# Seven comparison matrices a group, and ring places packed into two words

## The diff under test

Each node tile keeps its first edge tile (four matrices a group). A second edge tile is given only to the node tiles that go on into one, at most three in a group, so a group has seven matrices. A group where more would go on falls to the general path, as other unsuitable inputs did. As the extra matrices belong to a node tile that is known only at run time, their output column is a register too. Ring places of the four firsts are packed into one 32-bit word, those of the three extras and their three columns into a second; TensorE loads two words a group instead of eight and takes them apart with shifts and masks. `window_tables` computes all this in more, small VectorE steps. VectorE's second comparison of a group covers three tiles instead of four.

In `wide_pass` the four one-bank product buffers become two of two banks, a group's product is announced once instead of by halves, both sums (`add_up`) come in the next step, and the edge gathers run six groups ahead instead of two, in the loop form (`phased`, six steps a turn) that `narrow_pass` has.

```diff
+FIRSTS, EXTRAS = T, 3
+WINDOWS = FIRSTS + EXTRAS
+PLACES = 4
...
+def taken_apart(nc, words):
+    bits = RING.bit_length() - 1
+    def digit(word, shift, size):
+        return nc.s_assert_within((word >> shift) & (size - 1), 0, size - 1,
+                                  skip_runtime_bounds_check_because="masked to that size")
+    return ([digit(words[0], n * bits, RING) for n in range(FIRSTS)]
+            + [digit(words[1], n * bits, RING) for n in range(EXTRAS)]
+            + [digit(words[1], EXTRAS * bits + 2 * n, T) for n in range(EXTRAS)])
...
 def window_tables(pr):
-        LAST = 16 + 4 * B
+        LAST = 31 + 4 * B * T
...
 def narrow_pass(pr, cv):
...
             def places(g):
                 _, at = nc.values_load_multi_w_load_instructions(
-                    pr.t_slot[0:1, bass.ds(g.n(0, 2 * T), 2 * T)], engines=[mybir.EngineType.PE], min_val=0,
-                    max_val=RING - 1, skip_runtime_bounds_check_because="they are numbers modulo RING")
-                return at
+                    pr.t_slot[0:1, bass.ds(g.n(0, PLACES), 2)], engines=[mybir.EngineType.PE], min_val=0,
+                    max_val=(1 << 21) - 1, skip_runtime_bounds_check_because="they are built from numbers of bounded size")
+                return taken_apart(nc, at)
...
-                    for w in range(2):
-                        n = 2 * t + w
-                        mm = pe.matmul(both, onehot[:, s, n, :], ring[:, bass.ds(at[n] * (C * fo), C * fo)],
-                                       start=False, stop=(w == 1), skip_group_check=True)
+                    pe.matmul(both, onehot[:, s, t, :], ring[:, bass.ds(at[t] * (C * fo), C * fo)],
+                              start=False, stop=False, skip_group_check=True)
                 if u == 1:
+                    wait(pe, s_onehot, g.n(0, 2) + 2)
+                    for n in range(FIRSTS, WINDOWS):
+                        mm = pe.matmul(product[s][:, bass.ds(at[n + EXTRAS] * (C * fo), C * fo)], onehot[:, s, n, :],
+                                       ring[:, bass.ds(at[n] * (C * fo), C * fo)],
+                                       start=False, stop=True, skip_group_check=True)
                     mm.then_inc(s_product.sem, 1)
...
 def wide_pass(pr, cv):
+    D = PHASES
...
-        product = [pr.ps(c, f"f_product{i}") for i in range(4)]
+        product = [pr.ps(c, f"f_product{i}", (P, T * fo)) for i in range(2)]
...
-                    for w in range(2):
-                        n = 2 * t + w
+                    for half in range(2):
+                        pe.matmul(to, onehot[:, s, t, :], ring[:, bass.ds(at[t] * (2 * fo) + half * fo, fo)],
+                                  start=False, stop=False, skip_group_check=True)
+                if u == 1:
+                    wait(pe, s_onehot, g.n(0, 2) + 2)
+                    for n in range(FIRSTS, WINDOWS):
+                        to = bank[:, bass.ds(at[n + EXTRAS] * fo, fo)]
                         for half in range(2):
                             mm = pe.matmul(to, onehot[:, s, n, :], ring[:, bass.ds(at[n] * (2 * fo) + half * fo, fo)],
-                                           start=False, stop=(w == 1 and half == 1))
-                mm.then_inc(s_product.sem, 1)
+                                           start=False, stop=True, skip_group_check=True)
+                    mm.then_inc(s_product.sem, 1)
```

More of the change, by code:

```diff
@@ L269, in window_tables @@
     with ExitStack() as c:
[L270 to L273, removed]
+        tile = pr.sb(c, "w_tile", [WB, B, T])
+        turn = pr.sb(c, "w_turn", [WB, B, EXTRAS, T])
+        inner = pr.sb(c, "w_inner", [WB, B, EXTRAS, T])
+        base = pr.sb(c, "w_base", [WB, B, WINDOWS])
+        end = pr.sb(c, "w_end", [WB, B, T])
+        tail = pr.sb(c, "w_tail", [WB, B, T])
         firsts = pr.sb(c, "w_firsts", [WB, J2])
         below = pr.sb(c, "w_below", [WB, J2])
[L276 to L280, removed]
-        bad_sum = pr.sb(c, "w_bad_sum", [WB, 1])
[L282 to L285, removed]
+        n_base = pr.sb(c, "w_n_base", [WB, B, T])
+        n_end = pr.sb(c, "w_n_end", [WB, B, T])
+        start = pr.sb(c, "w_start", [WB, B, WINDOWS])
+        goes_on = pr.sb(c, "w_goes_on", [WB, B, T])
+        before = pr.sb(c, "w_before", [WB, B, T + 1])
+        off = pr.sb(c, "w_off", [WB, B, T])
+        picked = pr.sb(c, "w_picked", [WB, B, EXTRAS, T])
+        picks = pr.sb(c, "w_picks", [WB, B, EXTRAS, T])
+        value = pr.sb(c, "w_value", [WB, B, T])
+        column_of = pr.sb(c, "w_column_of", [WB, B, EXTRAS])
+        bad = pr.sb(c, "w_bad", [WB, 4, B, T])
+        bad_sum = pr.sb(c, "w_bad_sum", [WB, 1])
+        at = pr.sb(c, "w_at", [WB, B, WINDOWS], I32)
+        ring_at = pr.sb(c, "w_ring_at", [WB, B, WINDOWS], I32)
+        word = pr.sb(c, "w_word", [WB, B, 2])
+        digit = pr.sb(c, "w_digit", [WB, B, WINDOWS])
+        slot = pr.sb(c, "w_slot", [WB, B, PLACES], I32)
+        got = pr.sb(c, "w_got", [WB, NW, P])
         p_first = pr.ps(c, "p_first")
@@ L303, in _ @@
             pool.wait_ge(s_d.sem, 16)
-            for n in range(2 * B):
+            for n in range(NW):
                 pool.indirect_dma_start(got[:, n, :], None, dst_dram,
-                                        bass.IndirectOffsetOnAxis(ap=column[:, n:n + 1], axis=0),
+                                        bass.IndirectOffsetOnAxis(ap=at[:, n // WINDOWS, n % WINDOWS:n % WINDOWS + 1],
+                                                                  axis=0),
                                         bounds_check=RB * P - 1, oob_is_err=False).then_inc(s_g.sem, 16)
@@ L326, in _ @@
             pe.matmul(p_bad[0:1, 0:1], bad_sum[:, :], pr.one_col[0:WB, :], start=True, stop=True).then_inc(s_pe.sem, 1)
-            pe.wait_ge(s_x.sem, 2 * B)
-            for n in range(2 * B):
+            pe.wait_ge(s_x.sem, NW)
+            for n in range(NW):
                 mm = pe.transpose(p_win[n // PER][:, (n % PER) * WB:(n % PER + 1) * WB], got[:, n, :],
@@ L351, in _ @@
             for b in range(B):
[L352 to L358, removed]
+                for t in range(T):
+                    for lim, num in ((base, n_base), (end, n_end)):
+                        step(v.tensor_scalar(below[:, :], firsts[:, :], lim[:, b, t:t + 1], None, ALU.is_lt))
+                        step(v.tensor_reduce(num[:, b, t:t + 1], below[:, :], mybir.AxisListType.X, ALU.add))
@@ L359, in _ @@
+            step(v.memset(bad[:, :, :, :], 0.0))
+            step(v.memset(before[:, :, :], 0.0))
+            step(v.tensor_scalar(start[:, :, first], n_base[:, :, :], -1.0, 0.0, ALU.add, ALU.max))
+            step(v.scalar_tensor_tensor(out=bad[:, 0, :, :], in0=start[:, :, first], scalar=2.0, in1=n_end[:, :, :],
                                         op0=ALU.add, op1=ALU.is_lt))
-            step(v.scalar_tensor_tensor(out=off[:, :], in0=tile[:, :], scalar=-0.5, in1=start[:, :],
+            step(v.scalar_tensor_tensor(out=goes_on[:, :, :], in0=start[:, :, first], scalar=2.0, in1=n_end[:, :, :],
+                                        op0=ALU.add, op1=ALU.is_le))
@@ L361, in _ @@
+            step(v.scalar_tensor_tensor(out=off[:, :, :], in0=tile[:, :, :], scalar=-0.5, in1=start[:, :, first],
                                         op0=ALU.mult, op1=ALU.add))
[L362 to L365, removed]
@@ L374, in _ @@
-            for n in range(2 * B):
-                v.tensor_scalar(got[:, n, :], got[:, n, :], base[:, n // 2:n // 2 + 1], None,
+            step(v.tensor_scalar(bad[:, 1, :, :], off[:, :, :], float(-BEHIND), None, ALU.is_lt))
+            step(v.tensor_scalar(bad[:, 2, :, :], off[:, :, :], float(AHEAD), None, ALU.is_gt))
+            for t in range(T):
+                step(v.tensor_tensor(before[:, :, t + 1], before[:, :, t], goes_on[:, :, t], ALU.add))
+            step(v.tensor_scalar(bad[:, 3, :, 0], before[:, :, T], float(EXTRAS), None, ALU.is_gt))
@@ new lines, in _ @@
+            step(v.tensor_reduce(bad_sum[:, :], bad[:, :, :, :], mybir.AxisListType.XYZ, ALU.add))
+            step(v.tensor_tensor(picked[:, :, :, :], over(before[:, :, 0:T]), turn[:, :, :, :], ALU.is_equal))
+            step(v.tensor_tensor(picked[:, :, :, :], picked[:, :, :, :], over(goes_on[:, :, :]), ALU.mult))
+            step(v.tensor_tensor(picks[:, :, :, :], picked[:, :, :, :], inner[:, :, :, :], ALU.mult))
+            step(v.tensor_reduce(column_of[:, :, :], picks[:, :, :, :], mybir.AxisListType.X, ALU.add))
@@ new lines, in _ @@
+            step(v.tensor_scalar(value[:, :, :], base[:, :, first], FAR, None, ALU.add))
+            step(v.tensor_tensor(picks[:, :, :, :], picked[:, :, :, :], over(value[:, :, :]), ALU.mult))
+            step(v.tensor_reduce(base[:, :, extra], picks[:, :, :, :], mybir.AxisListType.X, ALU.add))
+            step(v.tensor_scalar(base[:, :, extra], base[:, :, extra], -FAR, None, ALU.add))
+            final = start[:, :, T - 1:T]
```

(134 more changed lines are left out.)

231 lines of the change are left out of this document (118 added, 113 removed).

## The computation

```python
def _sage_conv(x, src, dst, Wl, bl, Wr):
    msg_sum = jax.ops.segment_sum(x[src], dst, num_segments=N_NODES)
    deg = jax.ops.segment_sum(jnp.ones_like(src, dtype=x.dtype), dst, num_segments=N_NODES)
    mean = msg_sum / jnp.maximum(deg, 1.0)[:, None]
    return mean @ Wl.T + bl + x @ Wr.T
...
x = layernorm(x + conv_a2(relu(conv_a1(x))))                     # widths 128 -> 128 -> 128
x = layernorm(x + conv_b3(relu(conv_b2(relu(conv_b1(x))))))      # widths 128 -> 256 -> 256 -> 128
```

## Baseline

| | before |
|---|---|
| median of 3 executions | 5175.99 us (5173.64 to 5176.17) |
| profiled execution, its own time | 5174.76 us |
| its span | 5173.0 us |
| TensorE matmul busy | 4927.8 us, 95%, 42202 instructions |
| VectorE busy | 3703.9 us, 72% |
| ScalarE busy | 2552.2 us, 49% |
| GpSimd busy | 2593.5 us, 50% |
| DMA | 1007.08 MB, mean 195 GB/s |

### Its profile

How to read it: one execution, slowest core, us unless ns; L and a number is a source line. 1 busy time by engine, 2 the same in 40 slices (tenths; PEclk the granted TensorE clock), 3 DMA queues, 4 the chain that set the end, 5 groups by cost and what they waited for, 6 DMA issues and landing times. The chain is left out here.

```text
span 5173.0 us, 156513 instructions
## 1 busy us (share of the span) xinstructions
PE 4927.8 (95%) x42202; PEld 4871.6 (94%) x42203; DVE 3703.9 (72%) x10002; ACT 2552.2 (49%) x7254; POOL 2593.5 (50%) x3143
## 2 busy tenths in 40 slices
PE   1899989999998999999899999999999899999999
PEld 0788889999998999999899999999999899999999
DVE  4678876888887999999666666666676455555555
ACT  0455547777774333333333333333332566666666
POOL 1788866666654444444332222222221666666664
PEclk9999999999998999999999999999999999999999
DMA  1677777888875656666555555555554677777776
GB/s 30 169 212 208 210 202 202 228 228 230 228 225 162 196 194 196 195 198 194 167 174 179 174 174 180 173 175 180 172 176 163 209 227 227 226 229 226 226 228 192
DMA packets 1247579, 1007.08 MB, mean 195 GB/s; under 512 B 70406, under 2 KB 1178275, under 8 KB 1247492
## 3 DMA queue, kind: packets, MB, share of 16 engines
q1 hardware_dynamic: 1171780, 825.23, 51.8%
q0 software_dynamic: 75712, 180.76, 11.7%
HBM read 645.58 MB, written 360.13 MB: 194 GB/s over the span
## 5 line engine op out<-in xcount | busy, mean ns | idle before, releaser
L1222 PE MATMUL f_product_b<-f_ring_b,f_onehot_b 128*128 x6272 | 997.4, 281 | 0.0
L1222 PEld LDWEIGHTS f_product_b<-f_ring_b,f_onehot_b 128*128 128x128 f32 x6272 | 856.5, 189 | 0.0
L789 PE MATMUL m_product_a<-m_ring_a,m_onehot_a 128*128 x4704 | 847.6, 291 | 0.0
L1278 ACT ACTIVATE f_ring_b<-f_e_product_b,t_rec_all 128x256 f32 (+1 forms) x784 | 328.9, 471 | 1009.8 <-PE f_e_product_b L1235 1009.8
L1216 PE MATMUL f_product_b<-b_r_all,f_t_hi_b 128*128 128x256 f32 x2352 | 723.7, 308 | 0.0
L1155 POOL TENSOR_TENSOR f_held_b<-ones_all 1x1 f32<-1x1 f32 x390 | 71.4, 183 | 1243.5 <-ACT f_e_idx_b L1260 1153.4
L1218 PE MATMUL f_product_b<-b_r_all,f_t_lo_b 128*128 128x256 f32 x2352 | 661.7, 281 | 0.0
L1217 PE MATMUL f_product_b<-b_r_all,f_t_hi_b 128*128 128x256 f32 x2352 | 660.4, 281 | 0.0
L789 PEld LDWEIGHTS m_product_a<-m_ring_a,m_onehot_a 128*128 128x128 f32 x4704 | 652.4, 192 | 0.0
L912 DVE TENSOR_TENSOR m_onehot_b<-iota_all,t_win_all 128x512 f32<-128x512 f32 x392 | 278.0, 710 | 500.4 <-PE m_product_b L789 500.4
L912 DVE TENSOR_TENSOR m_onehot_a<-iota_all,t_win_all 128x512 fp32r<-128x512 f32 (+1 forms) x784 | 537.7, 687 | 103.0 <-PE m_product_a L789 94.6
(11 more groups left out here) (196 smaller groups left out, 12406.0 us busy)
## 6 DMA issues: line engine op xcount, KB each, us to landing
g<-f_rows_out_b SPq DMA_DIRECT2D x392, 512.0 KB
f_rows_in_b<-g SPq DMA_DIRECT2D x196, 512.0 KB, 4.1
m_rows_in_b<-g SPq DMA_DIRECT2D x196, 512.0 KB
m_t_full_a<-in_x_flat_dram SPq DMA_DIRECT2D x196, 256.0 KB
h<-m_rows_out_a SPq DMA_DIRECT2D x196, 256.0 KB
m_rows_in_a<-h SPq DMA_DIRECT2D x196, 256.0 KB
m_res_in_a<-in_x_dram SPq DMA_DIRECT2D x196, 256.0 KB
x<-m_rows_out_a SPq DMA_DIRECT2D x196, 256.0 KB
```

Source lines behind the costliest of these rows:

```text
L789: mm = pe.matmul(both, onehot[:, s, n, :], ring[:, bass.ds(at[n] * (C * fo), C * fo)], start=False, stop=(w == 1), skip_group_check=True)
L1222: mm = pe.matmul(to, onehot[:, s, n, :], ring[:, bass.ds(at[n] * (2 * fo) + half * fo, fo)], start=False, stop=(w == 1 and half == 1))
```

## Timing with the edit

New time over old: 1.1076, so slower.

The kernel after the change takes 5732.47 us (median of 8 executions, 5731.93 to 5733.97), the kernel before 5176.08 us beside it. The ratio is 1.1076, with a 95% interval of 1.1064 to 1.1088: it is 10.8% slower, where 5042 us had been forecast.

A forecast was written before the change was run, and what follows sets the result against it. TensorE was taken to bound a2, b1, b2 and b3, with a1 partly waiting for its own sequencer. Savings of 206 us, less 60 for the sequencer and 12 for setup, gave 134 us less: 5042 us, range 4975 to 5120.

The forecast's parts named there:

- the sequencer's term: On TensorE's sequencer: taking out ten digits at 46 ns adds about 0.46 us a group, hidden except for 60 us in a1.
- the cover: Queued matmuls hide the sequencer's added work: 1.2 us in b2, about 0.84 in a2, about 1.3 in b3, nothing in a1.
- The strongest way to the slower side: Two or more register operations a digit, 0.92 us a group, 180 us in a1, b1 stalls: about 5200 us; chance of slower 0.11.
- A matmul taken off: On TensorE: fewer matmuls save 94 us in the wide passes, 88 in a2 and b3, about 24 in a1; together 206.
- The setup: Before the first pass: the longer setup costs about 12 us.
- The later sums: In the wide passes: taken as covered, at no cost; only the slower case had them stall b1.

## Afterwards

### Why the prediction was wrong

**The main cause.** The change made TensorE's own sequencer the slowest part in three of the five passes (a1, a2, b1) and, in part, in b2. The shifts and masks that take the ring places out of the packed words run there, one after the other, ahead of the matmuls that need them. With the seven ring places stored in words of their own, so that one load brings eight words in place of two, and everything else of the change left in (seven matrices, run-time output columns, extras at the end, the new wide pass), twelve of these operations a group go and the kernel takes 5074.9 us in place of 5732.5: 658 us, more than the 556 us by which the change was slower. The other way round, twelve such operations a group added to the kernel before, with three small steps in the setup and nothing else, made it 5501.9 us in place of 5172.9.

**The step that failed** is the size of the sequencer's term. The prediction said that ten digits have to be taken out, that a register operation takes 46 ns, so 0.46 us more a group, and that this stays hidden but for 60 us in a1. Even there it charged 0.3 of the 0.46 us, though by its own words nothing was left to hide behind. Both factors were too small:
- Count. The ten digits took 15 shifts and masks, as five of them need both, and the run-time output columns add address operations. A group of a1 went from 14 to 31 register operations, 17 more and not 10.
- Price. 46 ns is how long such a row is recorded, not how long the sequencer is held. In the trace of the kernel after the change, a shift recorded as 36 ns is followed by the next operation at 97 ns, an address operation of 79 ns at 138 ns. By these, 17 more make 1.65 us a group and more, over three times 0.46. Only the load of two words, 0.54 us in place of 1.00 in a1, gives a part back.

With that size the cover goes too. The prediction read it off one load at the end of a group: 1.2 us in b2, 0.84 in a2. But the sequencer's work of a whole group has to fit into the matmuls' time as well. In a1 the distances of its instructions add up to 3.46 us for the 31 register operations, with the issue of 23 matmuls among them, 0.60 us for the load and 0.29 us for two semaphore instructions and the loop's branch: 4.34 us over one 200 us stretch, with next to no waiting in it. A group takes 4.32 us, while its matmuls alone need no more than the 3.13 us of before. In b1, 38.5 register operations and loads of 0.79 us come with 1.26 us of idle array at the head of a group. Group lengths rose by 1.19 us in a1, 0.59 in a2, 1.02 in b1, 0.25 in b2; in b3 a group became 0.08 us shorter. The Trainium skill, page "Advanced Engine Details and Errata", "Sequencer Loop", has engine instructions pushed into a queue and control instructions executed by the sequencer itself. The traces agree: in b1 of the kernel before, 26 register operations a group passed while the array was busy for all of 200 us, and with 38.5 it stood idle for 1.26 us at a group's head.

**The strongest way to the slower side** that the prediction named, two register operations a digit or more, was the right mechanism (15 for ten digits, and the addresses). It was priced at 0.92 us a group and 5200 us, again with 46 ns, and so ended 532 us short.

**What held, and what held in part.** A matmul taken off was worth what the distances of the starts had said in two passes: with the ring places in words of their own, b1 falls from 4.70 to 4.46 us a group and b3 from 5.77 to 5.55 (forecast 0.24 and 0.22 us). Elsewhere it wasn't: a2 falls by 0.15 us of 0.23, b2 by 0.07 of 0.24, and a1, where 0.12 us less was forecast in a pass that waited for its sequencer already, takes 0.13 us more. The setup starts the first pass 7 us later, forecast 12. The later sums and the two larger product buffers of the wide pass cost nothing that shows in b1, whose 4.46 us have both; for b2 that isn't shown.

**What stays open.** With the extras added into fixed output columns (which leaves out the right place of their sums), six operations a group fewer brought 568 us (5164.3 in place of 5732.5); with the ring places in words of their own, twelve fewer brought 658. So the first ones taken off are worth more each than the last. That fits a limit that is crossed. By the distances, three shifts or masks and three address operations are 3 x 0.097 + 3 x 0.138 = 0.71 us a group; a1 fell by 0.73. In b1, which fell by 1.05, the load was shorter too (0.54 us in place of 0.79): together 0.96, and 0.09 us stay without a reason. In b2 it is the other way: with the ring places in words of their own the load took 1.0 us and a group 7.39 us, with fixed columns 0.78 and 7.26. Why the same load is longer in one place than in another was not tried. Nor was what the 97 ns between two operations of 36 ns consist of.

### What to carry to other kernels

Packing values to load fewer words pays only if the sequencer that unpacks them has time: count its operations a loop turn and multiply by the distance of their starts, not by their recorded length, then compare with the matmuls' time of the same turn. That TensorE shows 100% busy doesn't say how near its sequencer is: b1 of the kernel before was busy for all of 200 us, and twelve shifts and masks more made each of its groups 0.96 us longer. Here seven matrices were worth 1.9% (5074.9 us in place of 5173.8) once the ring places lay in words of their own and the load kept to eight words.

### What the runs showed of the hardware that was not expected

- A load into TensorE's registers took at least 532 ns for two words, 587 ns for eight, and 1071 ns for ten: the step is between eight and ten.
- Ten words a group, laid at multiples of ten words, took 1.08 us in even groups (1.9 in b2) and 2.4 to 3.3 us in odd ones; at multiples of sixteen the alternation went, and with it 704 us of the kernel (5865.6 to 5162.0). That the odd ones lie across a boundary of sixteen words doesn't fit: groups laid at multiples of ten would cross one in a pattern that repeats after eight groups, and the rows alternate strictly, group for group, in all five passes. The odd groups begin at words 10, 30, 50 and so on of the table, none of them a multiple of four, the even ones at 0, 20, 40, which all are. That this is the cause was not tried; only these two layouts were.
- The same load varies with its surroundings: eight words took a median of 1.00 us in a1 of the kernel before and 0.59 us in a1 once its places were packed two to a word; ten words at multiples of sixteen took 1.08 us in b1 and 1.9 us in b2.
